# Moving batch 1's first router layer from TensorE to VectorE, and starting accumulators with the first product

**Trace summary.** One profiled execution on the slowest core, in us unless ns is written; L12 is line 12 of the kernel. 1 busy time (PEld: TensorE's weight loads), 2 busy tenths in 40 slices (PEclk: granted clock), 3 DMA queues, 4 the chain that ended last, 5 costly groups with the idle time before them and its releaser, 6 DMA issues.

```text
span 425.4 us, 6432 instructions
## 1 busy us (share of the span) xinstructions
PE 420.4 (99%) x1927; PEld 347.1 (82%) x1927; DVE 355.4 (84%) x637; ACT 288.8 (68%) x530; POOL 15.5 (4%) x28
## 2 busy tenths in 40 slices
PE   7999999999999999999999999999999999999997
PEld 4888888888888888888888788888888888888897
DVE  4987889898888989888888898888889886569996
ACT  5656586676877777676786978768677774666530
POOL 2910000000000000000100000000000000000000
PEclk9999999999999999999999999999999999999999
DMA  7621841202211120211211112621111000005495
GB/s 239 191 64 52 161 137 49 76 26 61 63 49 51 50 76 25 62 64 44 69 50 54 47 49 75 137 68 57 49 51 50 1 2 0 2 0 113 132 264 198
DMA packets 47617, 32.02 MB, mean 75 GB/s; under 512 B 20384, under 2 KB 45728, under 8 KB 47584
## 3 DMA queue, kind: packets, MB, share of 16 engines
q1 hardware_dynamic: 45200, 29.24, 24.4%
q10 hardware_dynamic: 1664, 1.45, 1.0%
q0 software_dynamic: 720, 0.93, 1.0%
HBM read 27.41 MB, written 4.20 MB: 74 GB/s over the span
## 4 chain that ended last, share of the span: by engine, by line
PE 97%; DMA 1%; SPq 0%; DVE 0%; issue 0%
PE turn L1263 64%; PE acc L1263 32%; DMA xo<-in_x_dram 1%; PE acc L1441 0%; SPq L343 0%; SPq L392 0%; PE turn L1470 0%; PE turn L1467 0%; PE turn L1471 0%; PE turn L1474 0%; DVE xo L1195 0%; PE acc L1357 0%; PE acc L1479 0%; PE acc L1365 0%; PE turn L1365 0%
## 5 line engine op out<-in xcount | busy, mean ns | idle before, releaser
L1263 PE MATMUL turn<-xT_hi,w_lo 128*128 128x512 f32 (+1 forms) x368 | 140.1, 381 | 0.0
L1263 PE MATMUL turn<-xT_hi,w_hi 128*128 128x512 f32 (+1 forms) x368 | 139.8, 380 | 0.0
L1263 PE MATMUL turn<-xT_lo,w_hi 128*128 128x512 f32 (+1 forms) x368 | 139.8, 380 | 0.0
L905 DVE TENSOR_TENSOR h_lo<-h,h_hi 128x512 fp32r<-128x512 f32 x96 | 66.9, 698 | 35.6 <-ACT h_hi L661 35.2
L1263 PEld LDWEIGHTS turn<-xT_hi,w_lo 128*128 128x128 f32 x368 | 69.2, 188 | 13.8 <-DVE kept L961 0.3
L1263 PEld LDWEIGHTS turn<-xT_hi,w_hi 128*128 128x128 f32 x368 | 69.2, 188 | 13.1
L1263 PEld LDWEIGHTS turn<-xT_lo,w_hi 128*128 128x128 f32 x368 | 69.2, 188 | 13.1
L1263 PE MATMUL acc<-h_hi,w_lo 128*128 128x512 f32 x192 | 75.0, 390 | 0.0
L1263 PE MATMUL acc<-h_hi,w_hi 128*128 128x512 f32 x192 | 74.7, 389 | 0.0
L1263 PE MATMUL acc<-h_lo,w_hi 128*128 128x512 f32 x192 | 74.7, 389 | 0.0
L661 ACT ACTIVATE h_hi<-h 128x512 fp32r<-128x512 f32 x96 | 60.4, 629 | 7.2 <-DVE h L895 7.2
(11 more groups left out here) (171 smaller groups left out, 451.7 us busy)
## 6 DMA issues: line engine op xcount, KB each, us to landing
w_raw<-n_L_cond_skill_gate_dram SPq DMA_DIRECT2D x16, 256.0 KB, 3.0
w_raw<-in_L_cond_skill_up_dram SPq DMA_DIRECT2D x16, 256.0 KB, 3.0
w_raw<-n_L_cond_skill_down_dram SPq DMA_DIRECT2D x16, 256.0 KB, 2.7
w_raw<-_L_cond_shared_down_dram SPq DMA_DIRECT2D x8, 256.0 KB, 2.9
w_raw<-_L_cond_shared_gate_dram SPq DMA_DIRECT2D x7, 256.0 KB, 3.4
w_raw<-in_L_cond_shared_up_dram SPq DMA_DIRECT2D x7, 256.0 KB, 3.0
xo<-in_x_dram SPq DMA_DIRECT2D x3, 512.0 KB, 5.4
f_raw<-in_x_dram SPq DMA_DIRECT2D x16, 64.0 KB, 2.4
```

Source lines behind the costliest of these rows:

```text
L905: ve.tensor_tensor(h_lo[:, m % RING, :], h32[:, m % 2, :], h_hi[:, m % RING, :].bitcast(fp32), ALU.subtract).then_inc(h_split, 1)
L1263: ins = pe.matmul(o, l, r, start=start and i == 0, stop=stop and i == len(passes) - 1, skip_group_check=True)
```

**Timings so far.**

| | before |
|---|---|
| median of 3 runs | 427.21 us |
| the profiled execution, its own time | 427.53 us |
| its span in the trace | 425.4 us |
| TensorE busy | 420.4 us, 99% |
| TensorE weight loads busy | 347.1 us, 82% |
| VectorE busy | 355.4 us, 84% |
| ScalarE busy | 288.8 us, 68% |
| GpSimd busy | 15.5 us, 4% |
| chain that ended last | TensorE 97%, DMA 1% |
| granted TensorE clock | 1.00 |

**Task.**

```python
# first layer: out = sum of gated MLPs, shared expert + top 2 of 8, per batch
c = L0_cond(x, cond_8, ...)                       # (2, 1024, 256)
# second layer
last = c[:, -1, :]
logits = gelu(last @ Wp1 + bp1) @ Wp2 + bp2       # exact gelu
sel = argmax(softmax(logits))
h = gelu(c @ W1[sel] + b1[sel])
reasoned = h @ W2[sel] + b2[sel]
result = x + c + 0.3 * (reasoned @ Wo + bo)
```

**Change tried.** Batch 1's first router layer is computed as batch 0's is: VectorE turns c's last 32 tokens (`turn_ends`), SyncE stores the last one to DRAM and loads it back over all partitions (`spread_last`), and VectorE multiplies it with `wp1_t` and sums (`router_hidden`). The second layer (`router_out`) stays on TensorE, and moves from between two `inner` products to the middle of the fold. On ScalarE and VectorE the steps of the router move behind the `inner` products of the second half, and in between the two halves of the fold. The accumulators are no longer cleared by small products with zeros: the first downward product starts them. The weights `wp1` in TensorE's order and their load are gone, and `wp1_t` has memory of its own.

```diff
+        def spread_last(eng, b):
+            eng.wait_ge(c_last_turned, b + 1)
+            eng.dma_start(c_last[b].rearrange("(k g i) -> g k i", k=KH, i=QB),
+                          c_ends[QB - 1:P:QB, :].rearrange("g (k i) -> g k i", k=KH)).then_inc(c_last_stored[b], 16)
+            eng.wait_ge(c_last_stored[b], 16)
+            eng.dma_start(c_row(b), c_last[b].partition_broadcast(P)).then_inc(c_row_loaded[b], 16)
...
+            spread_last(sp, 1)
             load_expert(1)
...
-            pool.dma_start(wp1[:, :, :], Wp1.rearrange("(k p) n -> p k n", p=P)).then_inc(router_loaded, 16)
...
+            spread_last(pool, 0)
...
@@ ScalarE, behind the last chunk
                 inner(0, 2)
                 inner(0, 3)
-                if b == 0:
-                    router_gelu(1, acc[:, 1, 0, 0:1])
-                    load_table(ACT.Exp, 6)
-                    router_exp(1)
-                    load_table(ACT.Gelu, 7)
                 inner(1, 0)
                 inner(1, 1)
+                if b == 0:
+                    router_gelu(1)
+                    load_table(ACT.Exp, 6)
                 for i in range(2):
+                    if b == 0 and i:
+                        router_exp(1)
+                        load_table(ACT.Gelu, 7)
                     sc.wait_ge(fold_done, 2 * b + i + 1)
...
@@ VectorE, behind the last chunk
                 inner(0, 0)
                 if b == 0:
                     take_moe(1, 1)
+                    turn_ends(1)
                 inner(0, 1)
...
-                if b == 0:
-                    router_logits(1, acc[0:1, 1, 1, 0:E])
-                    router_choice(1)
-                else:
+                if b:
                     flip_c(1, 1)
                     flip_c(1, 0)
                 inner(1, 0)
+                if b == 0:
+                    router_hidden(1)
                 inner(1, 1)
+                if b == 0:
+                    router_logits(1, acc[0:1, 1, 1, 0:E])
                 for i in range(2):
+                    if b == 0 and i:
+                        router_choice(1)
                     ve.wait_ge(fold_hi_done, 2 * b + i + 1)
...
@@ TensorE
                         for k in range(KH):
                             pe.wait_ge(c_copied[k], 2 - t)
-                        clear(t)
...
-                                 h_hi[:, r, :], h_lo[:, r, :])], False, j == STEPS - 1 and i == IT - 1)
+                                 h_hi[:, r, :], h_lo[:, r, :])], j == 0 and i == 0, j == STEPS - 1 and i == IT - 1)
...
                     if f % 2:
                         last.then_inc(fold_done, 1)
+                    if (b, f) == (0, 1):
+                        router_out(1, acc[0:1, 1, 1, 0:E])
...
                     pe.wait_ge(x_summed, 4)
-                    clear(1)
-                    clear(0)
...
-            router_hidden(acc[:, 1, 0, 0:1])
             inner(0, 1, 0)
-            router_out(1, acc[0:1, 1, 1, 0:E])
             inner(0, 1, 1)
```

More of the change, by code:

```diff
@@ L131, in adaln_moe_ffn @@
         zeros = sb("zeros", [P, HALF], mybir.dt.bfloat16)
-        wp1 = sb("wp1", [P, KH, P])
+        wp1_t = sb("wp1_t", [P, H])
         wp2 = sb("wp2", [P, E])
@@ L147, in adaln_moe_ffn @@
         nav = sb("nav", [P, 1])
-        nav_sum = sb("nav_sum", [P, 1])
+        nav_sum = sb("nav_sum", [P, B])
         table_seed = sb("table_seed", [P, 8])
@@ L162, in adaln_moe_ffn @@
         wp1_q = w2_t[:, HALF:HALF + H]
-        wp1_t = b2_row
         x_sum = {XT1: c32[:, 0, 0, :], XV2: c32[:, 0, 1, :], XV3: c32[:, 1, 0, :], XV4: c32[:, 1, 1, :]}
@@ L202, in c_blocks, with c_row @@
             return c_all(b)[:, t, :, :].rearrange("p k n -> p (k n)")
-        c_row = wo_q[:, 0:H]
+        def c_row(b):
+            return wo_q[:, b * H:(b + 1) * H]
         c_ends = b2_terms[:, 0:KH * QB]
@@ L229, in adaln_moe_ffn @@
         c_turns = nc.dram_tensor("c_turns", (B, 2, P, KH * HALF), fp32, kind="Internal").ap()
-        c_last = nc.dram_tensor("c_last", (H,), fp32, kind="Internal").ap()
+        c_last = nc.dram_tensor("c_last", (B, H), fp32, kind="Internal").ap()
         acc = ctx.enter_context(nc.psum_tensor("acc", [P, 2, KH, HALF], fp32))
@@ L304, in adaln_moe_ffn @@
         c_last_turned = sem("c_last_turned")
-        c_last_stored = sem("c_last_stored")
-        c_row_loaded = sem("c_row_loaded")
+        c_last_stored = [sem(f"c_last_stored{b}") for b in range(B)]
+        c_row_loaded = [sem(f"c_row_loaded{b}") for b in range(B)]
         nav_gelu = sem("nav_gelu")
@@ L599, in bias_c, with router_gelu @@
                                   bias=c_bias[:, k:k + 1]).then_inc(c_biased, 1)
-            def router_gelu(b, source):
+            def router_gelu(b):
                 sc.wait_ge(nav_done, b + 1)
-                sc.activation(nav[:, :], source, ACT.Gelu, bias=bp1_c[:, :]).then_inc(nav_gelu, 1)
+                if b:
+                    sc.wait_ge(rlogit_done, b)
+                sc.activation(nav[:, :], nav_sum[:, b:b + 1], ACT.Gelu, bias=bp1_c[:, :]).then_inc(nav_gelu, 1)
             def router_exp(b):
@@ L633, in table_of_router @@
                 if n == NAV:
-                    sc.wait_ge(router_loaded, 64)
+                    sc.wait_ge(router_loaded, 48)
                     load_table(ACT.Gelu, 0)
-                    router_gelu(0, nav_sum[:, :])
+                    router_gelu(0)
                 if n == LOGITS + 1:
@@ L930, in beside @@
                 if k == 2:
-                    turn_ends()
+                    turn_ends(0)
                 if k == 5:
-                    router_hidden()
+                    router_hidden(0)
                 if 4 <= k < 8:
@@ L1043, in bias @@
                     ve.wait_ge(b2o_done, KH * b + m)
-                else:
-                    ve.wait_ge(nav_done, 1)
+                if m == 0:
+                    ve.wait_ge(nav_done, b + 1)
                 ve.scalar_tensor_tensor(b2_terms[:, :], wo_t[:, m * H:(m + 1) * H], MIX, b2_row[:, :],
@@ L1053, in bias, with turn_ends, router_hidden @@
                                             ).then_inc(c_bias_done, 1)
[L1055 to L1059, removed]
+            def turn_ends(b):
+                ve.wait_ge(c_copied[0], 2 * b + 1)
+                ve.wait_ge(c_copied[1], 2 * b + 1)
+                if b:
+                    ve.wait_ge(b2o_done, KH * b)
+                ve.transpose(c_ends.rearrange("p (k i) -> p k i", k=KH), c_all(b)[:, 1, :, HALF - QB:HALF]
                              ).then_inc(c_last_turned, 1)
-            def router_hidden():
+            def router_hidden(b):
                 ve.wait_ge(wp1_turned, 1)
[L1065 to L1068, removed]
+                ve.wait_ge(c_row_loaded[b], 16)
+                ve.wait_ge(c_last_stored[b], 16)
+                ve.scalar_tensor_tensor(b2_terms[:, :], wp1_t[:, :], 1.0, c_row(b), ALU.mult, ALU.mult,
+                                        accum_out=nav_sum[:, b:b + 1]).then_inc(nav_done, 1)
             def router_logits(b, source):
@@ L1350, in pair @@
                 product(A, [w_term(C, PU1, i, XV4)], False, True).then_inc(m_done[4], 1)
[L1352 to L1359, removed]
             def router_out(b, o):
                 if b == 0:
-                    pe.wait_ge(router_loaded, 64)
+                    pe.wait_ge(router_loaded, 48)
                 pe.wait_ge(nav_gelu, b + 1)
@@ L1475, in first_tile @@
                     last.then_inc(done, 1)
[L1477 to L1480, removed]
             pe.wait_ge(zeros_ready, 1)
             for _ in range(WARM):
-                clear(1, HALF)
+                for m in range(KH):
+                    pe.matmul(acc[:, 1, m, :], zeros[:, 0:P], zeros[:, :], start=True, stop=True, skip_group_check=True)
             pe.wait_ge(ident_ready, 1)
```

**Effect.** New time over old: 1.0066, so slower.

The kernel after takes 429.78 us, the median of 5 executions (429.04 to 431.18), against 427.23 us for the kernel before (427.12 to 427.41): a ratio of 1.0066, with a 95% interval of 1.0056 to 1.0077. It is slower by 2.5 us.

The account below looks back on a forecast made before the run. TensorE was taken to bound the kernel, busy 99% of the span; VectorE's delay, less 0.6 us of slack, leaves it 1.6 to 2.1 us later whatever it saved, so 427.2 + 1.7 = 428.9 us, range 427.0 to 430.2.

Parts of the forecast that it names:

- TensorE's own savings: On TensorE: eight two-column clears and four passes of batch 1's router layer removed, nothing added, together about 0.95 us less.
- the clears alone: On TensorE: removing eight two-column clears saves 0.20 us at the head and 0.15 us for each of two pairs.
- the router layer on TensorE: Batch 1's router layer: removing its four passes saves 0.36 us, plus 0.09 us on the product behind.
- The late choice: Batch 1's expert index, behind the moved router steps: found at about 385.2 us instead of 381.6, 3.6 us later.
- The way through DRAM: The new store and load of c fit into free time, its last tokens being copied by about 373.3 us.
- VectorE's delay: VectorE's first turn of W2 waits for all eight loads, landing near 394.2 us, so VectorE falls back 2.2 to 2.7 us.
- TensorE's waits: TensorE's last products need the fold's low parts; after 0.6 us of slack they come 1.6 to 2.1 us later.
- the place that was forecast: TensorE's last products, which need the fold's low parts from VectorE: 1.6 to 2.1 us later than before.
- The sum: Whole kernel: 427.2 us before plus 1.7 us, giving 428.9 us.

**Why the prediction was right in its outcome, and where one step missed.**

**The main cause.** The kernel got slower because batch 1's expert is chosen 3 us later, so that its matrix W2 lands after VectorE wants it, and all that stands behind W2 in VectorE's order slips by about 3 us. TensorE needs two things from there. The first is the sum `y(2)` (batch 0's third output block, read from PSUM), which frees the PSUM bank that batch 1's second inner product, `inner(1, 0, 1)`, writes; the second, 13 us further on, is the low parts of the fold (the product of W2 and Wo) for batch 1's last products. Making only that load late in the kernel before cost 2.0 us (429.35 against 427.33 us). Making only that load early in the kernel after, with a constant expert in place of the chosen one, brought it from 429.78 us to 426.66 us.

**TensorE's own savings (forecast 0.95 us) are real, but half of them is lost again.** With the clears alone gone, the kernel took 426.62 us against 427.33, 0.7 us less and within 0.2 to 1.0 us; worked out had been 0.5 us. With the whole change in but the load early, 426.66 us: the other 0.45 us, of the router layer on TensorE, were taken back by a wait of 0.52 us for the low parts of batch 0's fold. The prediction had not counted this wait, though it had put two table loads ahead of the fold's second half. With the router's steps in their old order this wait was 1.44 us.

**The late choice (forecast 3.6 us) holds.** The index came at 384.6 us instead of 381.45, 3.15 us later than before, and the loads started 3.4 us later. The way through DRAM had been called free, and is: the row landed 2.3 us before it was wanted, and with the dot product on VectorE but the router's steps in their old order the kernel took 427.76 us, 2.0 us less than after.

**VectorE's delay (forecast 2.2 to 2.7 us) was sized too small.** The turn of W2 started at 394.81 us instead of 391.46, 3.35 us later. The index was even 0.45 us earlier than worked out (384.75 at its end, where 385.2 had been taken); what was short was the way from there to the turn, 10.1 us where 9.0 had been taken. The last of W2's eight loads was issued at 391.6 us, 3.3 us later than before, but the turn could only begin 3.2 us behind it; the prediction had used 2.3 us, the median landing of all these loads, for the one that comes last. In a second trace of the same kernel the turn started at 394.14 us, 2.7 us later than before, so part of the 3.35 differs from one execution to the next.

**Of TensorE's waits one was missed.** The prediction let TensorE run on until batch 1's last products, 1.6 to 2.1 us late because they need the fold's low parts. In both traces of the kernel after, TensorE stands still earlier, 2.43 and 2.24 us before `inner(1, 0, 1)`, for the PSUM bank that `y(2)` must have read; and in front of the last products it then doesn't wait (low parts done at 414.5 us, products at 415.06, in the first). The prediction followed VectorE's chain to its last consumer and passed over an earlier one that stood on it too. But both these traces are of executions whose clock fell behind the standstill, and that fall held TensorE back by 1.6 us in the first. At the full clock the place that was forecast is there: with only the load late in the kernel before, TensorE lost 1.73 us before `inner(1, 0, 1)` and another 0.3 us in front of batch 1's last products, which started right behind the low parts and 1.92 us later than before, and the chain that ended last ran through those low parts and not through the standstill. No trace at the full clock was kept of the kernel after. An estimate from the traces: its `y(2)` starts at 400.12 us, and with the 12.32 us that lay between `y(2)` and the low parts in the kernel with the late load, these would start at 412.44 and release the last products at about 413.8, where TensorE, without the 1.6 us, would come at 413.46. That is 2.6 us later than before, and the executions at a clock of 1.000 took 2.4 to 2.6 us longer.

With `y(1)` taken ahead of W2's turns and `y(2)` right behind them, the kernel took 427.68 us, where the one after, beside it on the same chip, took 430.38. The standstill before `inner(1, 0, 1)` was gone, and TensorE lost 0.81 us in front of the last products.

**The sum** (428.9 us) was 0.9 us below the median of 429.78, and 0.1 to 0.9 below the three of its executions with a clock of 0.999 or 1.000. The missed standstill had little weight in it, since at the full clock the time spent there is not waited again in front of the last products; VectorE's delay, 3.35 us instead of 2.2 to 2.7, had more. The lower clock, 0.9 to 1.4 us in some executions, was not foreseen, and it follows the standstill that was missed; that the standstill brings it is likely but not shown, since four of nine executions had no such fall.

**What to carry to other kernels.**

When a decision that releases loads is moved, follow the loads to their first consumer, and from there every consumer of that engine's order behind it, the earliest first: a PSUM bank that was freed late stopped TensorE here for 2.4 us, as a missing operand would. Work in an engine's order that doesn't need the late data belongs ahead of the wait for it, where it is free; here a split and one sum moved ahead of the wait for W2, and a second sum moved right behind W2's turns, won back 2.7 us of 3.1 (430.38 to 427.68, with the kernel before at 427.24). A change of two parts is worth timing apart: the clears alone were a gain that the moved router hid.

**What the runs showed of the hardware.**

After TensorE had stood still for 2.2 to 2.4 us (in two traces), its granted clock fell to 0.50, not at once but 1.0 to 1.2 us after it had started again, and came back some 3.4 us later. The mean granted clock was 0.995 or 0.996 in five of the nine executions of the kernel after, the two traced ones among them; in the others it stayed at 0.999 or 1.000. With only the load late in the kernel before, where the traced standstill was 1.7 us, the mean was 1.000 in all four. The products at the lower clock were 0.43 us apart instead of 0.23.

The eight issues of W2's loads, the same instructions in the same order, took 4.57 us before, 5.86 us in the profiled execution after, and 4.43 us when that kernel was profiled again; in the four other traces read here it was between 4.51 and 5.46 us. One single issue of the 5.86 us took 1.73 us, where the median is 0.40. What stretched it is open.
